# Decay attention: the value product moved to the end of the step, the diagonal block between the second and the third score

## The chip, the cores and the metric

The program runs on one core of one Trainium2 chip. The metric is the device time of one execution in microseconds (us), lower is better. A difference of about 0.2% (2.4 us) is what a measurement of this kernel can tell from no change.

## The reference, cut to what matters

The program is a stack of eight residual layers on 2 x 1024 tokens of width 128. Only the fifth, the attention with a decay, is touched:

```python
def _L1_attn_a_ref(x, W_q, W_k, W_v, W_o, W_down_kv, W_up_k, W_up_v):
    q = x @ W_q
    k = x @ W_k
    v = x @ W_v
    latent_kv = (k + v) @ W_down_kv
    k_rec = heads(latent_kv @ W_up_k)      # 16 heads of 8
    v_rec = heads(latent_kv @ W_up_v)
    scores = einsum('bhqd,bhkd->bhqk', heads(q), k_rec) / sqrt(d)
    decay = exp(-0.01 * abs(t[:, None] - t[None, :]))
    attn = softmax(scores * decay, axis=-1)
    out = einsum('bhqk,bhkd->bhqd', attn, v_rec)
    return merge(out) @ W_o
```

All tokens enter as sequences of 1024, two of them, so each head has 1024 x 1024 scores.

## The kernel before, in words

The order of the work is written out by hand: each engine has its own program (`a1_pe`, `a1_act`, `a1_dve`), and semaphores tie them together. The 32 pairs of sequence and head are done in eight groups of four heads. A group has 16 steps, one for each half of the queries (512) and each tile of 128 keys, so the loop has 128 steps, `T` = 0 to 127.

What one step does:

- TensorE (PE) makes four scores (`scores_pe`, L1014), one for each head, as a 128 x 512 block. They land by turns in two PSUM banks, so a score waits until the exponential two scores before it has emptied its bank (`s_free`). Heads 0 and 2 lie on rows 0 to 63 of the array, heads 1 and 3 on rows 64 to 127; the order is 0, 2, 1, 3.
- ScalarE (ACT) takes the exponential of each (`exp_act`, L1039) into `PT`, which has two buffers.
- PE multiplies `PT` of the step before with the values (`pv_pe`, L1030), once all its exponentials are there.
- Every even step is a diagonal step: 128 of the 512 queries meet their own keys. Its scores are only 384 wide (in one or two pieces); the diagonal block of the four heads is made apart in a bank of its own, `D_BANK`. PE makes it one step ahead (`diag_pe`, L981), VectorE (DVE) multiplies it by a table (`fix_dve`, L1054), PE subtracts the maxima in the diagonal step itself (`diag_max_pe`, L994), and ACT takes one exponential of all four (`diag_exp_act`, L1045). Both PE parts are four products of 128 columns, two heads and then the other two; the second two wait until the first two have landed (`dg_even`).
- For a later group, PE makes two units a step (`unit_pe`, L916): the raw scores of 128 queries with 1024 keys, in two halves, into one of two pairs of banks. DVE takes the row maximum of each (`unit_dve`, L926). A unit's banks come free when DVE is through (`p1_free`). The units end after step 115 (`RING` = 116); from then on the scores have four banks.

Every eighth step, `T` = 3, 11, 19 and so on to 115, is a turn: PE transposes 32 collected maxima through `D_BANK` (`maxima_pe`, L935), DVE splits them (`maxima_dve`, L949 and L951), and DMAs bring them into place. In a turn the diagonal block of the next step can only be made after that. Every eighth step, `T` = 8, 16 and so on, ACT also copies the finished half of an output from PSUM (`half_out`, L1050), which waits for the value product of the last step.

PE before runs a step as: first score, half a unit, second score, half a unit, value product of the step before, third score, half a unit, two diagonal products, fourth score, half a unit, two diagonal products. After step 115, PE also has projections (L1071) to do between the steps.

Of the kernel before, what the change touches and what calls it, by code (L numbers as in the profile page):

```python
# [104 lines left out]
def build(nc, W, out):  # L105

    ctx = ExitStack()
    with ctx:
# [996 lines left out]
        def a1_pe(t):  # L1105
            a1_prep_pe(t)
            t.wait_ge(a1_v, 1 + NCH)
            for u in range(LEAD):
                unit_pe(t, u, 0)
                unit_pe(t, u, 1)  # L1110
                if u == NTH + 1:
                    maxima_pe(t, 0)
            diag_pe(t, 0, HEADS[0:2])
            diag_pe(t, 0, HEADS[2:4])
            t.wait_ge(a1_neg, 2)
            for T in range(NSTEP):
                n, s = divmod(T, NS)
                u = LEAD + 2 * T
                turn = TURNS.get(T)

                def unit(k, half):
                    if u < NUNIT:
                        unit_pe(t, u + k, half)

                def diag(heads):
                    if is_diag(T):
                        diag_max_pe(t, T, heads)
                    elif T + 1 < NSTEP:
                        diag_pe(t, T + 1, heads)
                if s % NKT == 0:  # L1130
                    t.wait_ge(pk_m, 64 * (T // NKT + 1))
                if s == 0:
                    t.wait_ge(vg_in, n + 1)
                scores_pe(t, T, 0)
                unit(0, 0)
                scores_pe(t, T, 1)
                unit(0, 1)
                if T >= RING:
                    scores_pe(t, T, 2)
                    scores_pe(t, T, 3)  # L1140
                if T == SIXTH_FREE:
                    t.wait_ge(ln_free, 1 + late_count(LN5[0], 1))
                if T == PROJ_FROM:
                    t.wait_ge(p1_free, NUNIT)
                for c, a in PROJ_PE.get(T, ()):
                    project_pe(t, c, a)
                if T > 0:
                    pv_pe(t, T - 1)
                if T < RING:
                    scores_pe(t, T, 2)  # L1150
                unit(1, 0)
                if turn is None:
                    diag(HEADS[0:2])
                else:
                    maxima_pe(t, turn)
                if T < RING:
                    scores_pe(t, T, 3)
                unit(1, 1)
                if turn is not None:
                    diag(HEADS[0:2])  # L1160
                diag(HEADS[2:4])
                if T == LN5_AT:
                    t.wait_ge(x_ready, 1 + NCH * 4 + 2)
                    center_pe(t, LN5[0], 0, 6, XR)
                if T == LN5_AT + 2:
                    variance_pe(t, LN5[0], 0, 6)
                if T == LAST_SUMS:
                    last_sums_pe(t, 2)
            pv_pe(t, NSTEP - 1)
            last_sums_pe(t, 3)  # L1170
            project_pe(t, 3, 0)
            project_pe(t, 3, 1)
            project_pe(t, 3, 2)
            project_pe(t, 3, LAST)

        def a1_act(a):
            a1_prep_act(a)
            for T in range(NSTEP):
                n, s = divmod(T, NS)
                if T >= 2:  # L1180
                    a.wait_ge(pv_free, T - 1)
                for i in range(GH):
                    exp_act(a, T, i)
                if T == LN5_AT:
                    square_act(a, LN5[0], 0, 6)
                if T == LN5_AT + 2:
                    root_act(a, LN5[0], 0, 6)
                if s == NKT:
                    half_out(a, n, 0)
                if s == 0 and n > 0:  # L1190
                    half_out(a, n - 1, 1)
                if is_diag(T):
                    diag_exp_act(a, T)
                if T == LAST_SUMS:
                    last_inverse_act(a, 2)
            half_out(a, NGRP - 1, 1)
            last_inverse_act(a, 3)

        def a1_dve(v):
            a1_prep_dve(v)  # L1200
            for u in range(LEAD):
                unit_dve(v, u)
                if u == NTH - 1:
                    both_sides_dve(v, 0)
                if u == NTH + 1:
                    maxima_dve(v, 0)
            for T in range(NSTEP):
                n, s = divmod(T, NS)
                u = LEAD + 2 * T
                if is_diag(T):  # L1210
                    fix_dve(v, T)
                if T in TURNS:
                    both_sides_dve(v, TURNS[T])
                if u < NUNIT:
                    unit_dve(v, u)
                if T in TURNS:
                    maxima_dve(v, TURNS[T])
                if u < NUNIT:
                    unit_dve(v, u + 1)
                if s == RECIPROCAL_AT and n > 0:  # L1220
                    v.wait_ge(den_in, 16 * n)
                    v.reciprocal(RS, RS).then_inc(den_r, 1)
# [932 lines left out]
```

## Time and profile before

| | |
|---|---|
| three runs | 1192.64, 1194.77 (median), 1195.42 us |
| the profiled execution's own time | 1193.0 us |
| its span in the trace | 1191.2 us |
| loop of the decay attention, first score to last value product | 308.3 to 705.6 us of the span |
| steps 2 to 115, from the first score of step 2 | from 315.14 us |
| mean granted TensorE clock, whole span | 0.958 of 2.4 GHz |
| busy over the span | PE 88%, DVE 64%, ACT 54%, POOL 16% |

The own time is the span and some 1.8 us around it. PE's matmuls are pipelined, and the trace models their ends; the starts are what can be read. So a stage is read here from the start of one row to the start of the next that needs it.

### The profile page before, as it was taken

The page shows a single profiled execution, that of the slowest core. Times are in us where ns is not written, and L with a number is a line of the kernel's source. Part 1 is how long each engine was busy: PE and PEld are TensorE (multiplying, and loading weights), DVE is VectorE, ACT ScalarE, POOL GpSimd, SP SyncE. Part 2 cuts the span into 40 slices and gives each one's busy share as a digit, 9 for nine tenths or more (in the row PEclk, how much of TensorE's full clock was granted, in tenths as well). Part 3 has the DMA queues.
Part 4 walks back from the last instruction along what each step waited for, and adds up shares of the span by engine and source line. Part 5 has one row for each costly group of instructions (what it writes and reads, how often), then busy time and mean ns, then how long its engine had stood idle before and what let it go on. Part 6 is the DMA issues. An engine that isn't in the chain of part 4 may idle for free.

```text
span 1191.2 us, 14247 instructions
## 1 busy us (share of the span) xinstructions
PE 1049.5 (88%) x5224; PEld 399.8 (34%) x5224; DVE 765.8 (64%) x1234; ACT 645.8 (54%) x1098; POOL 185.8 (16%) x107
## 2 busy tenths in 40 slices
PE   5899998986988888888888999998899757999998
PEld 2233333331233332333333333443333222344343
DVE  2677236279999999989998222015599998983200
ACT  4687455262477777777777653326753464413321
POOL 0222800033000000000000000000064213460000
PEclk9899999996799999999999989999899978999999
DMA  7000000069623032130000000000000000000000
GB/s 255 1 1 1 0 0 1 31 236 290 114 37 61 3 60 42 21 61 4 7 8 3 6 1 0 1 0 1 0 1 0 1 0 1 1 0 1 18 1 18
DMA packets 31194, 38.24 MB, mean 32 GB/s; under 512 B 7964, under 2 KB 22300, under 8 KB 30744
## 3 DMA queue, kind: packets, MB, share of 16 engines
q1 hardware_dynamic: 31128, 37.37, 12.5%
q8 instruction: 41, 0.67, 0.2%
q14 instruction: 25, 0.20, 0.1%
HBM read 23.23 MB, written 13.86 MB: 31 GB/s over the span
## 4 chain that ended last, share of the span: by engine, by line
PE 54%; ACT 15%; DVE 10%; issue 3%; DMA 1%; SPq 1%; DVEq 0%; POOL 0%; ACTq 0%
PE PS L1430 17%; PE PS L1030 11%; ACT arena L1039 8%; PE PS L1014 5%; DVE ffn L926 3%; ACT arena L1045 3%; PE PS L1419 2%; PE PS L1420 2%; PE PS L1439 2%; PE PS L916 1%; PE PS L1071 1%; DVE arena L1653 1%; PE PS L1605 1%; PE PS L981 1%; PE PS L1595 1%
## 5 line engine op out<-in xcount | busy, mean ns | idle before, releaser
L926 DVE CUSTOM_DVE_ANT_0 ffn<-PS,XP 128x1024 bf16<-128x1024 f32 x256 | 304.4, 1217 | 29.8 <-PE PS L916 29.8
L1039 ACT ACTIVATE arena<-PS 128x384 f32<-128x384 f32 (+1 forms) x512 | 252.8, 550 | 126.5 <-PE PS L1014 125.4
L916 PE MATMUL PS<-arena 48*128 48x512 bf16 (+3 forms) x704 | 195.4, 344 | 12.4 <-DMA arena<-scr 7.5
L1014 PE MATMUL PS<-arena 50*128 50x512 bf16 (+3 forms) x640 | 157.7, 322 | 18.4 <-ACT arena L1039 11.6
L1030 PE MATMUL PS<-arena 128*32 128x512 f32 (+1 forms) x1280 | 138.3, 521 | 17.8 <-ACT arena L1045 17.6
L1458 ACT ACTIVATE arena<-PS,w_scl 128x512 f32<-128x512 f32 x64 | 43.7, 687 | 157.6 <-PE PS L1430 157.5
L1430 PE MATMUL PS<-arena,w_h1T 128*128 128x512 f32 x256 | 117.8, 606 | 11.3 <-DVE arena L1468 6.6
L1430 PE MATMUL PS<-arena,w_h2T 128*128 128x512 f32 x256 | 114.9, 594 | 0.0
L1014 PEld LDWEIGHTS PS<-arena 50*128 50x128 bf16 x640 | 44.7, 94 | 153.4 <-ACT arena L1039 140.8
L1653 DVE TENSOR_TENSOR_SCAN arena<-arena 128x512 f32<-128x512 f32 x64 | 83.1, 1299 | 0.1
L1682 POOL TENSOR_TENSOR arena<-arena 128x512 f32<-128x512 f32 x32 | 58.6, 1832 | 154.8 <-DVE arena L1661 154.8
L1430 PEld LDWEIGHTS PS<-arena,w_h1T 128*128 128x128 f32 x256 | 48.8, 194 | 73.1 <-issue 56.5
L1475 DVE SCALAR_TENSOR_TENSOR XR<-PS,w_scl,XR 128x512 f32<-128x512 f32 x8 | 6.0, 750 | 101.1 <-PE PS L1439 101.1
L1430 PEld LDWEIGHTS PS<-arena,w_h2T 128*128 128x128 f32 x256 | 48.1, 190 | 59.4 <-issue 55.3
L916 PEld LDWEIGHTS PS<-arena 48*128 48x128 bf16 x704 | 54.3, 97 | 33.5 <-DVE MX L926 21.6
L1054 DVE TENSOR_TENSOR PS<-PS,w_fixT 128x512 f32<-128x512 f32 x64 | 44.3, 692 | 18.9 <-PE PS L981 18.9
L1644 DVE TENSOR_TENSOR arena<-arena,PS 128x512 f32<-128x512 f32 x64 | 42.8, 669 | 18.0 <-PE PS L1589 17.9
L1451 ACT ACTIVATE arena<-PS,w_scl 128x512 f32<-128x512 f32 x32 | 21.8, 687 | 59.5 <-PE PS L1420 59.5
L1030 PEld LDWEIGHTS PS<-arena 128*32 128x32 f32 x1280 | 31.9, 109 | 58.6 <-issue 49.5
L503 DVE TENSOR_TENSOR arena<-arena 128x896 f32<-128x896 f32 (+1 forms) x40 | 43.9, 1138 | 8.4 <-ACT arena L444 7.9
L877 POOL TENSOR_TENSOR arena<-arena 128x1024 f32<-128x1024 f32 x7 | 16.6, 2368 | 206.7 <-DMA arena<-rscr 206.7
L981 PE MATMUL PS<-arena 48*128 48x128 bf16 x256 | 36.2, 222 | 9.4 <-DVE MH L951 8.1
(219 smaller groups left out, 1538.9 us busy)
## 6 DMA issues: line engine op xcount, KB each, us to landing
arena<-scr SPq DMA_DIRECT2D x64, 192.0 KB, 5.8
scr<-arena SPq DMA_DIRECT2D x16, 384.0 KB, 5.3
scr<-arena SPq DMA_DIRECT2D x16, 256.0 KB, 4.7
scr<-arena SPq DMA_DIRECT2D x16, 128.0 KB, 3.1
XP<-xT SPq DMA_DIRECT2D x1, 1024.0 KB, 4.8
w_h1T<-h1T SPq DMA_DIRECT2D x1, 1024.0 KB, 8.1
w_h2T<-h2T SPq DMA_DIRECT2D x1, 1024.0 KB, 8.4
arena<-MH SPq DMA_DIRECT2D x64, 4.0 KB, 1.7
```

What stands on the lines that cost most here:

```text
L503: v.tensor_tensor(e, e, window, ALU.mult).then_inc(a0_masked, 1)
L916: mm = t.matmul(PS[:, bank, k0 - lo:k1 - lo], packed(m, g, v, slice(q * P, (q + 1) * P), KP), packed(m, g, 2 + v, slice(k0, k1), KP), star ...
L926: v.tensor_tensor_reduce(JUNK[:, u % 2, :], PS[:, bank:bank + 2, :].rearrange("p a b -> p (a b)"), STRIP[:, at:at + S], 1.0, -3.0e38, ALU. ...
L981: mm = t.matmul(PS[:, D_BANK, g * P:(g + 1) * P], packed(n, g, 2, cols, KP), packed(n, g, 0, cols, KP), start=(g == 0), stop=False, skip_g ...
L1014: mm = t.matmul(PS[:, score_bank(T, i), at:at + b_ - a_], packed(n, g, 2 + v, slice(kt * P, (kt + 1) * P), KP + MROWS), packed(n, g, v, sl ...
L1030: mm = t.matmul(PS[32 * g:32 * g + 32, O_BANK, q:q + b_ - a_], VG[:, n % 2, kt, g, :], PT[:, T % 2, g, a_:b_], start=(s % NKT == 0 and m = ...
L1039: nc.scalar.activation(PT[:, T % 2, score_head(T, i), a0_:a1_], PS[:, score_bank(T, i), a0_:a1_], ACT.Exp).then_inc(s_free, 1)
L1054: v.tensor_tensor(PS[:, D_BANK, :], PS[:, D_BANK, :], fixT[:], ALU.mult).then_inc(dg_fix, 1)
L1430: mm = t.matmul(PS[:, blk, :], (h1T, h2T)[layer][:, kk * HID1 + blk * P:kk * HID1 + (blk + 1) * P], F1_H[F1_IN[layer][j]][:, kk, :], start ...
L1458: nc.scalar.activation(F1_H[F1_OUT[layer][j]][:, blk, :], PS[:, blk, :], ACT.Gelu, scale=scl[:, s0 + blk:s0 + blk + 1]).then_inc(f1_g, 1)
L1653: v.tensor_tensor_scan(h, h, DBX[:, u % 2, :], 0.0 if c % 2 == 0 else HL[:, n:n + 1], ALU.mult, ALU.add).then_inc(m_st, 1)
L1682: nc.gpsimd.tensor_tensor(s[i - 1], s[i - 1], s[i], ALU.add).then_inc(m_pair, 1)
```

## The change

PE's step becomes: first score, half a unit, second score, half a unit, the four diagonal products, third score, half a unit, fourth score, half a unit, value product of the step before. In a turn the transposition stands where the diagonal products are, and the diagonal products follow the value product, in the turn and in the step after it. DVE multiplies the diagonal block one unit earlier: in the step ahead of the diagonal step, between its two units (in a turn behind both). ACT takes the diagonal's exponential ahead of the copy `half_out`, not behind it.

```diff
@@ a1_pe
                 if T >= RING:
                     scores_pe(t, T, 2)
                     scores_pe(t, T, 3)
+                if turn is not None:
+                    maxima_pe(t, turn)
+                elif T - 1 not in TURNS:
+                    diag(HEADS[0:2])
+                    diag(HEADS[2:4])
+                if T < RING:
+                    scores_pe(t, T, 2)
+                unit(1, 0)
+                if T < RING:
+                    scores_pe(t, T, 3)
+                unit(1, 1)
...
                 if T > 0:
                     pv_pe(t, T - 1)
-                if T < RING:
-                    scores_pe(t, T, 2)
-                unit(1, 0)
-                if turn is None:
+                if T in TURNS or T - 1 in TURNS:
                     diag(HEADS[0:2])
-                else:
-                    maxima_pe(t, turn)
-                if T < RING:
-                    scores_pe(t, T, 3)
-                unit(1, 1)
-                if turn is not None:
-                    diag(HEADS[0:2])
-                diag(HEADS[2:4])
+                    diag(HEADS[2:4])
@@ a1_act
                 for i in range(GH):
                     exp_act(a, T, i)
+                if is_diag(T):
+                    diag_exp_act(a, T)
...
-                if is_diag(T):
-                    diag_exp_act(a, T)
@@ a1_dve
+            fix_dve(v, 0)
             for T in range(NSTEP):
...
-                if is_diag(T):
-                    fix_dve(v, T)
                 if T in TURNS:
                     both_sides_dve(v, TURNS[T])
                 if u < NUNIT:
                     unit_dve(v, u)
                 if T in TURNS:
                     maxima_dve(v, TURNS[T])
+                elif not is_diag(T) and T + 1 < NSTEP:
+                    fix_dve(v, T + 1)
                 if u < NUNIT:
                     unit_dve(v, u + 1)
+                if T in TURNS:
+                    fix_dve(v, T + 1)
```

PE, diagonal step 14, from its second score to its end, before (L1014 score, L916 half a unit, L1030 value product of step 13, L994 diagonal products):

```order
L1014 MATMUL PS<-arena 128x384 [waits s_free]
L916 MATMUL PS<-arena 128x512
L1030 MATMUL PS<-arena 32x512 [waits s_free]
L1030 MATMUL PS<-arena 32x512 x3
L1014 MATMUL PS<-arena 128x384 [waits s_free]
L916 MATMUL PS<-arena 128x512 [waits p1_free]
L994 MATMUL PS<-arena,negb 128x128 [waits dg_fix]
L994 MATMUL PS<-arena,negb 128x128
L1014 MATMUL PS<-arena 128x384 [waits s_free]
L916 MATMUL PS<-arena 128x512
L994 MATMUL PS<-arena,negb 128x128 [waits dg_even]
L994 MATMUL PS<-arena,negb 128x128
```

The same stretch in the change:

```order
L1014 MATMUL PS<-arena 128x384 [waits s_free]
L916 MATMUL PS<-arena 128x512
L994 MATMUL PS<-arena,negb 128x128 [waits dg_fix]
L994 MATMUL PS<-arena,negb 128x128
L994 MATMUL PS<-arena,negb 128x128 [waits dg_even]
L994 MATMUL PS<-arena,negb 128x128
L1014 MATMUL PS<-arena 128x384 [waits s_free]
L916 MATMUL PS<-arena 128x512 [waits p1_free]
L1014 MATMUL PS<-arena 128x384 [waits s_free]
L916 MATMUL PS<-arena 128x512
L1030 MATMUL PS<-arena 32x512 [waits s_free]
L1030 MATMUL PS<-arena 32x512 x3
```

The value product has gone from behind the second score to behind the fourth, and the four diagonal products now stand together where it was. In an odd step the same holds with L981 for L994.

PE, the turn of step 11, from the transposition (L935) to the first score of step 12, before:

```order
L935 MATMUL PS<-w_ident,MXD 32x128 [waits dg_free,m_c]
L1014 MATMUL PS<-arena 128x512 [waits s_free]
L916 MATMUL PS<-arena 128x128
L916 MATMUL PS<-arena 128x384
L981 MATMUL PS<-arena 128x128 [waits m_l,dg_free]
L981 MATMUL PS<-arena 128x128
L981 MATMUL PS<-arena 128x128 [waits dg_even]
L981 MATMUL PS<-arena 128x128
L1014 MATMUL PS<-arena 128x128 [waits s_free]
```

The same stretch in the change:

```order
L935 MATMUL PS<-w_ident,MXD 32x128 [waits dg_free,m_c]
L1014 MATMUL PS<-arena 128x512 [waits s_free]
L916 MATMUL PS<-arena 128x512 [waits p1_free]
L1014 MATMUL PS<-arena 128x512 [waits s_free]
L916 MATMUL PS<-arena 128x128
L916 MATMUL PS<-arena 128x384
L1030 MATMUL PS<-arena 32x256 [waits dg_free,s_free]
L1030 MATMUL PS<-arena 32x256 x7
L981 MATMUL PS<-arena 128x128 [waits m_l,dg_free]
L981 MATMUL PS<-arena 128x128
L981 MATMUL PS<-arena 128x128 [waits dg_even]
L981 MATMUL PS<-arena 128x128
```

The diagonal products still close the turn, but now with the value product right ahead of them, and the transposition stands one score earlier.

ACT, step 8, its four exponentials and what follows, before (L1050 is the copy, L1045 the diagonal's exponential):

```order
L1039 ACTIVATE arena<-PS 128x384 [waits s_s] x3
L1050 COPY arena<-PS 128x512 [waits pv_free]
L1045 ACTIVATE arena<-PS 128x4x128 [waits dg_m]
L1039 ACTIVATE arena<-PS 128x512 [waits s_s,pv_free]
L1039 ACTIVATE arena<-PS 128x512 [waits s_s] x3
```

In the change:

```order
L1039 ACTIVATE arena<-PS 128x384 [waits s_s] x3
L1045 ACTIVATE arena<-PS 128x4x128 [waits dg_m]
L1050 COPY arena<-PS 128x512 [waits pv_free]
L1039 ACTIVATE arena<-PS 128x512 [waits s_s,pv_free]
L1039 ACTIVATE arena<-PS 128x512 [waits s_s] x3
```

The copy and the diagonal's exponential have changed places.

## Rows read from the trace of the kernel before

**Rows 1.** The page's busy times, and the chain of waits of 415 to 450 us by line

```profile
PE 1049.5 (88%) x5224; PEld 399.8 (34%) x5224; DVE 765.8 (64%) x1234; ACT 645.8 (54%) x1098; POOL 185.8 (16%) x107
by line: PE PS L1030 35.6%; ACT arena L1039 26.1%; PE PS L1014 14.5%; ACT arena L1045 7.5%; issue 5.5%; PE PS L916 3.9%; PE PS L981 3.2%; DVE MH L949 1.7%; DVE MH L951 1.7%; PE PS L935 1.3%; ACT arena L1050 0.3%; DVEq L947 0.1%
```

**Rows 2.** Stretches: us; busy PE, PEld, DVE, ACT, POOL (count); PE clock, DMA share, GB/s

```profile
428.40:452.40 24.00, 20.97 (x201) 7.44 (x197) 21.82 (x41) 17.82 (x37) 2.37 (x1) 1.00 0.12 21
310.00:315.00 5.00, 5.00 (x29) 1.55 (x27) 3.32 (x6) 2.88 (x7) 0.00 (x0) 0.50 0.85 142
```

**Rows 3.** Timeline of PE, steps 38 to 40: start, us, what, [idle before <-releaser]

```profile
424.10 1.06 PE L1030 MATMUL PS<-arena 128*32 128x512 f32 x8
425.10 0.33 PE L1014 MATMUL PS<-arena 50*128 50x384 bf16 x1
...
425.33 0.27 PE L994 MATMUL PS<-arena,negb 50*128 50x128 bf16 x2
...
425.66 0.28 PE L994 MATMUL PS<-arena,negb 50*128 50x128 bf16 x2
426.01 0.39 PE L1014 MATMUL PS<-arena 50*128 50x512 bf16 x1
...
426.39 0.39 PE L1014 MATMUL PS<-arena 50*128 50x512 bf16 x1
...
426.97 1.07 PE L1030 MATMUL PS<-arena 128*32 128x512 f32 x8 [0.19 <-ACT arena L1045]
427.97 0.39 PE L1014 MATMUL PS<-arena 50*128 50x512 bf16 x1
...
429.53 0.33 PE L1014 MATMUL PS<-arena 50*128 50x384 bf16 x1
...
429.85 1.07 PE L1030 MATMUL PS<-arena 128*32 128x512 f32 x8
```

**Rows 4.** Timeline of ACT, steps 38 and 40

```profile
425.47 0.87 ACT L1039 ACTIVATE arena<-PS 128x384 f32<-128x384 f32 x2 [0.83 <-PE PS L1014]
426.23 0.60 ACT L1045 ACTIVATE arena<-PS 128x512 f32<-128x512 f32 x1
...
431.98 0.59 ACT L1050 COPY arena<-PS 128x512 f32<-128x512 f32 x1
432.44 0.63 ACT L1045 ACTIVATE arena<-PS 128x512 f32<-128x512 f32 x1
```

**Rows 5.** Timeline of PE: second scores of steps 41, 43, 45; turn 43's diagonal block

```profile
432.15 0.39 PE L1014 MATMUL PS<-arena 50*128 50x512 bf16 x1
...
438.35 0.39 PE L1014 MATMUL PS<-arena 50*128 50x512 bf16 x1
...
441.38 0.56 PE L981 MATMUL PS<-arena 48*128 48x128 bf16 x3 [0.52 <-DVE MH L951]
441.72 0.23 PE L1014 MATMUL PS<-arena 50*128 50x128 bf16 x1
...
444.65 0.39 PE L1014 MATMUL PS<-arena 50*128 50x512 bf16 x1
```

**Rows 6.** Timeline of PE and DVE: a unit's last product, and its maximum on DVE

```profile
428.31 0.38 PE L916 MATMUL PS<-arena 48*128 48x512 bf16 x1
428.73 1.22 DVE L926 CUSTOM_DVE_ANT_0 ffn<-PS,XP 128x1024 bf16<-128x1024 f32 x1 [0.28 <-PE PS L916]
```

**Rows 7.** Timeline of PE and ACT, step 124: diagonal products, and the exponential waiting on them

```profile
694.99 0.62 PE L994 MATMUL PS<-arena,negb 50*128 50x128 bf16 x4
695.65 0.60 ACT L1045 ACTIVATE arena<-PS 128x512 f32<-128x512 f32 x1 [4.03 <-PE PS L994]
```

**Rows 8.** Timeline of PE: first scores of steps 1 and 2

```profile
310.50 0.63 PE L1014 MATMUL PS<-arena 50*128 50x512 bf16 x1
...
315.14 0.28 PE L1014 MATMUL PS<-arena 50*128 50x256 bf16 x1
```

**Rows 9.** Timeline of PE, behind the units: the value product of step 120

```profile
679.13 1.06 PE L1030 MATMUL PS<-arena 128*32 128x512 f32 x8 [0.64 <-ACT arena L1045]
```

## The prediction

> **What bounds the kernel now.** First the page's busy times and the chain of waits over a few steps of the loop [rows 1]: PE is busy 88% of the span, yet in the loop the chain runs through value products (L1030, 36%), exponentials of ACT (L1039, 26%) and scores (L1014, 15%). It hops between PE and ACT, so neither engine's busy sum is the bound; the hops are. Second the busy times of a stretch of eight steps [rows 2]: 24.0 us, of which DVE works 21.8 and ACT 17.8, with PE's clock at 1.00. DVE is the engine with least to spare, and 21.8 us for eight steps is what the loop could fall to if only DVE counted. Third the timeline of PE [rows 3] and of ACT [rows 4], to see which wait ends last.
>
> The loop has one circle on PE. The third score goes out (425.10), ACT takes exponentials three and four, which frees the two banks for the next step's first (426.01) and second score (426.39), and then comes the value product (426.97), which must end before the next third score (427.97). From third score to next second score it is 426.39 - 425.10 = 1.29 us where the scores are 384 wide (behind an even step) and 429.53 - 427.97 = 1.56 us where they are 512 wide [rows 3]. From second score to value product it is 429.85 - 429.53 = 0.32 us if nothing is missing. But behind an even step it is 426.97 - 426.39 = 0.58: the product waits for the diagonal's exponential (0.19 us of idle, released by L1045), because ACT takes that behind exponential four (425.47, then 426.23 [rows 4]). From value product to third score it is 427.97 - 426.97 = 1.00. Sum of two steps: 1.29 + 0.58 + 1.00 + 1.56 + 0.32 + 1.00 = 5.75, against 432.15 - 426.39 = 5.76 read directly [rows 3, 5].
>
> Two things come on top. Where ACT copies an output half, the copy (431.98) stands ahead of the diagonal's exponential (432.44) [rows 4], and the pair of steps takes 438.35 - 432.15 = 6.20, 0.44 more. A pair with a turn takes 444.65 - 438.35 = 6.30, 0.54 more [rows 5].
>
> **The change, part by part.**
>
> *Value product to the end of the step.* No instruction is added or removed. The circle is turned by half a step: now first score, its exponential, third score (same bank), and fourth score behind exponential two; then the value product, then the next first score. The gaps are the same kind as in the rows: first to fourth score 1.29 (even) or 1.56 (odd), fourth score to value product 0.32, value product to next score 1.00 [rows 3]. What falls away is the wait: the value product now belongs to the step before, whose diagonal exponential is a whole step old. Two steps: 1.29 + 1.56 + 2 x 1.32 = 5.49. That is 5.76 - 5.49 = 0.27 less a pair; steps 2 to 115 are 57 pairs: **-15.4 us**. The diagonal's exponential (about 0.5 us of ACT's time until the next can start) now lies beside the value product, in which ACT waited 0.83 us before [rows 4]. If that cover were gone, its 0.5 us would come back in each pair.
>
> *The diagonal block between second and third score.* PE waits there for exponential one, so the four products fill a gap. They start some 0.45 us behind the first score (an estimate: second score and half a unit stand ahead), the second two follow 425.66 - 425.33 = 0.33 later [rows 3], and PE is past them 0.1 later, at 0.9. The third score is due at 426.01 - 425.10 = 0.91 in an even step [rows 3], later in an odd one. Even a third score 0.2 late costs nothing, since the fourth waits for its own exponential until 1.29 or 1.56. I take 0; the far end is 0.1 a step, 11 us.
>
> *DVE's table product one unit earlier.* In the odd step it stands between the two units. DVE's units come in 0.42 us behind their last product [rows 6]; the load of DVE is unchanged, 21.8 in what becomes 23.2 us for eight steps. PE's half unit with the third score needs the unit before it off its banks; by the same sums it is, 0.1 us ahead. I take 0. The cover is DVE's spare time, about 0.3 us a pair; if DVE were late by more, PE would wait for `p1_free` and carry the fourth score behind it.
>
> *Copy behind the diagonal's exponential.* It now waits for the last value product, which ends 0.07 us behind the next first score's start, and then stands in front of that score's exponential. Between 0 and the present 0.44; the copy would end about 0.1 to 0.2 too late for it, so I take 0.2. Gain 0.24 in each of 14: **-3.4 us**. The denominators on SP's queue start later by less than a step, of six that they have.
>
> *Turns.* The diagonal products stand behind the value product, in the turn and in the step after it, where nothing else waits: each adds what the row of a turn shows from the block's start to the next score, 441.72 - 441.38 = 0.34 [rows 5]. And in the step after the turn ACT's exponential of the block comes late: 0.66 behind the products' start [rows 7], so 0.32 behind the next first score, where it holds that score's exponential until about 0.8 instead of 0.42: 0.37. Together 1.05, against 0.54 now: +0.51 in each of 15 turns: **+7.7 us**. Bounds: 0.34 (only one block shows) to 2.
>
> *Begin of the loop.* The first steps run at half clock: 0.50 (1.2 GHz of 2.4) from 310 to 315 us [rows 2], and step 1 lasts 315.14 - 310.50 = 4.64 us [rows 8] instead of 2.88. The first value product now comes half a step later. Between 0 and one more such step, 1.76; I take the middle, **+0.9 us**. The Trainium skill ("TensorE: Matmul & The Clock Gate", section "What's actually happening") has it that the slow clock is the default state and activity releases it. The trace agrees so far: 0.50 under the thin stream ahead of the loop, 1.00 in it. By that rule alone the term would stand at its upper end, 1.8.
>
> *Behind the units (steps 116 to 127).* PE is the bound there, with its projections, and its work is the same. Waits like the 0.64 us for the diagonal's exponential in step 121 [rows 9] go. Between -2 and 0: **-0.8 us**.
>
> **Sum:** -15.4 - 3.4 + 7.7 + 0.9 - 0.8 = -11.0 us, on the profiled execution's 1193.0: **1182.0 us**. The median of the three runs stands 1.8 above that execution; the range allows for it.
>
> **The rivals.**
>
> *DVE becomes the bound at once (faster still).* If the turns cost nothing more than now and every gap closes, the loop falls towards DVE's 21.8 us for eight steps [rows 2]: 14.25 x (24.0 - 21.8) = 31 us less at the most, 1162; half of it, 1177, lies in my range. For it: DVE is the fullest engine. Against it: PE's circle of 5.49 a pair is longer than DVE's work. Chance of under 1174: 0.06.
>
> *Nothing gained.* The gap between second and third score is not as empty as I think: the diagonal products, now with nothing between their two halves, hold the third and fourth score by 0.1 us a step. Then 114 x 0.1 eats the 11 us: 1193. Against it: the slack of 0.2 above. Chance 0.07.
>
> *The turn breaks the rhythm (slower).* In the turn and the step after it the diagonal block and its exponential are in series with everything: value product, four products, DVE's table product behind both units, four products, ACT's exponential, and only then the next step's first exponential; the odd step after it then needs the block's bank back before its own diagonal products, which now stand ahead of its third score. If this costs 2.5 us a turn instead of 1.05, the 15 turns lose 22 us more: 1204. It decides from 1.05 + 11.0 / 15 = 1.8 us a turn. For it: the waits are real, and the engines are in order. Against it: by the rows each link has its time worked out above. Chance 0.08.
>
> *The change does not do what it says.* The order on PE shows that it does; no chance is kept for it.
>
> **How the numbers follow.** My forecast, faster by 3 to 19 us, has 0.79; with the rival of DVE that makes faster by over 0.2% (2.4 us, about what a measurement can tell) 0.85. Within 0.2% is the second rival, 0.07, slower the third, 0.08. The range of 8 in 10 is 1174 to 1191: below 1174 the turns would have to be free and DVE nearly the bound; above 1191 most of the rivals two and three lie, and the unknown ends (diagonal products, begin of the loop, the median's 1.8 us) are inside.
>
> **What would show it.** In the profile after: a plain pair of steps at 5.5 us instead of 5.76; no idle time of PE before L1030 released by L1045 in the loop, and instead idle time before third and fourth scores released by L1039; DVE's 21.8 us in some 23.2; pairs with a copy at about 5.7; the turn and the pair after it together about 1.05 above plain ones. Wrong it would be if idle time before a score or half a unit is released by DVE (L926) in most steps, if the third score starts right at the end of the diagonal products with no wait for ACT, or if the clock in the loop falls under 1.00.

## The result, and the profile after

The changed kernel takes **1189.91 us** (median of 20 runs, 1185.37 to 1195.72), the kernel before in the same comparison 1194.14 us (20 runs, 1191.09 to 1195.63): ratio 0.9967, 95% interval 0.9952 to 0.9981. It is 4 us faster, where 12 were forecast; the time lies inside the range. Its profiled execution took 1186.92 us, 6.1 less than the one of before. That difference can be laid out stage by stage, from starts of rows in the two traces:

| stage | before | after | difference | forecast |
|---|---|---|---|---|
| up to the loop's first score | 308.33 | 309.18 | +0.85 | none |
| steps 0 and 1 (first score to that of step 2) | 6.81 | 7.68 | +0.87 | +0.9 |
| steps 2 to 115 | 343.16 | 337.40 | **-5.76** | **-11.1** |
| step 116 to the end of the last value product | 47.32 | 46.87 | -0.45 | -0.8 |
| behind the loop, to the span's end | 485.58 | 483.97 | -1.6 | none |

So the miss lies in the 114 steps of the steady loop. The busy times of a stretch of eight steps of it, with one turn and one copy, in the columns of [rows 2]:

```profile
421.11:444.76 23.65, 21.69 (x200) 7.30 (x197) 22.26 (x40) 18.07 (x37) 2.37 (x1) 1.00 0.42 74
```

Eight steps take 23.65 us against 24.00 [rows 2], still at a granted clock of 1.00, and DVE has 1.4 us to spare. Busy times of the whole span have hardly moved from [rows 1] (PE 1055.0, DVE 767.9, ACT 649.0 us): the gain is all waiting time. Next the timeline of PE, steps 38 (first score at 424.07) to 40 (429.68), left of it start and us:

```profile
424.07 0.33 PE L1014 MATMUL PS<-arena 50*128 50x384 bf16 x1
...
424.40 0.65 PE L994 MATMUL PS<-arena,negb 50*128 50x128 bf16 x4
425.04 0.33 PE L1014 MATMUL PS<-arena 50*128 50x384 bf16 x1
...
425.42 0.33 PE L1014 MATMUL PS<-arena 50*128 50x384 bf16 x1
...
425.74 1.06 PE L1030 MATMUL PS<-arena 128*32 128x512 f32 x8
426.74 0.39 PE L1014 MATMUL PS<-arena 50*128 50x512 bf16 x1
...
428.37 0.39 PE L1014 MATMUL PS<-arena 50*128 50x512 bf16 x1
...
428.68 1.06 PE L1030 MATMUL PS<-arena 128*32 128x512 f32 x8
429.68 0.33 PE L1014 MATMUL PS<-arena 50*128 50x384 bf16 x1
```

The order is the one that the diff asks for: the four diagonal products (424.40) stand in the gap between second and third score. The value product (425.74) starts 0.32 us behind the fourth score (425.42), and the next first score 1.00 behind that (426.74); both gaps are those of the forecast. The 0.19 us of idle time for the diagonal's exponential [rows 3] are gone. The groups of idle time show it for the whole program: 17.8 us stood before L1030 in the kernel before, and now none (last column; first the row of before, then that of the change):

```profile
L1030 PE MATMUL PS<-arena 128*32 128x512 f32 (+1 forms) x1280 | 138.3, 521 | 17.8 <-ACT arena L1045 17.6 <-ACT arena L1039 0.2
L1030 PE MATMUL PS<-arena 128*32 128x512 f32 (+1 forms) x1280 | 138.1, 522 | 0.0
```

But from first to fourth score it is 425.42 - 424.07 = 1.35 us in the even and 428.37 - 426.74 = 1.63 in the odd step. The forecast had 1.29 and 1.56. Sum of two steps: 1.35 + 1.63 + 2 x 1.32 = 5.62 us, and not 5.49. Where the 0.06 us of each step come in is seen on ACT (timeline, steps 38 to 41):

```profile
424.50 1.79 ACT L1039 ACTIVATE arena<-PS 128x384 f32<-128x384 f32 x4 [0.73 <-PE PS L1014]
426.18 0.59 ACT L1045 ACTIVATE arena<-PS 128x512 f32<-128x512 f32 x1
427.22 2.16 ACT L1039 ACTIVATE arena<-PS 128x512 f32<-128x512 f32 x4 [0.45 <-PE PS L1014]
...
431.80 0.59 ACT L1045 ACTIVATE arena<-PS 128x512 f32<-128x512 f32 x1
432.49 0.59 ACT L1050 COPY arena<-PS 128x512 f32<-128x512 f32 x1
...
437.56 0.59 ACT L1045 ACTIVATE arena<-PS 128x512 f32<-128x512 f32 x1
```

ACT idles now ahead of the first exponential (0.73 and 0.45 us), and this one starts 424.50 - 424.07 = 0.43 us behind its score in the even step and 427.22 - 426.74 = 0.48 in the odd. Before, ACT idled ahead of the third exponential, and that followed its score by 425.47 - 425.10 = 0.37 [rows 3, 4]. The diagonal's exponentials, one in each even step, serve as a ruler: 431.80 - 426.18 = 5.62 is a plain pair, 437.56 - 431.80 = 5.76 one with a copy (432.49).

### The profile page after: what moved, and what is told of

It reads as the page before. It is cut to its first block, busy times and chain, and to the rows that moved or that the text cites. A ratio compares the mean times of both kernels' runs of the same rounds, so it can differ in the third digit from the quotient of the medians.

```text
span 1185.1 us, 14237 instructions
## 1 busy us (share of the span) xinstructions
PE 1055.0 (89%) x5214; PEld 395.7 (33%) x5224; DVE 767.9 (65%) x1234; ACT 649.0 (55%) x1098; POOL 187.4 (16%) x107
## 4 chain that ended last, share of the span: by engine, by line
PE 59%; ACT 11%; DVE 10%; issue 3%; DMA 1%; SPq 1%; ACTq 0%; DVEq 0%
PE PS L1434 17%; PE PS L1030 11%; PE PS L1014 8%; ACT arena L1039 6%; DVE ffn L926 3%; PE PS L994 2%; PE PS L1443 2%; PE PS L916 2%; PE PS L1423 2%; DVE arena L1657 2%; PE PS L1424 2%; PE PS L1071 1%; DVE arena L1648 1%; PE PS L1609 1%; PE PS L1599 1%
## 5 line engine op out<-in xcount | busy, mean ns | idle before, releaser
L1039 ACT ACTIVATE arena<-PS 128x384 f32<-128x384 f32 (+1 forms) x512 | 248.9, 544 | 103.7 <-PE PS L1014 101.0
L916 PE MATMUL PS<-arena 48*128 48x512 bf16 (+3 forms) x704 | 185.6, 345 | 13.0 <-DMA arena<-scr 8.1
L1014 PE MATMUL PS<-arena 50*128 50x512 bf16 (+3 forms) x640 | 157.5, 323 | 16.9 <-ACT arena L1039 11.3
L1030 PE MATMUL PS<-arena 128*32 128x512 f32 (+1 forms) x1280 | 138.1, 522 | 0.0
L1014 PEld LDWEIGHTS PS<-arena 50*128 50x128 bf16 x640 | 43.0, 95 | 144.9 <-ACT arena L1039 127.3
L916 PEld LDWEIGHTS PS<-arena 48*128 48x128 bf16 x704 | 50.7, 97 | 36.0 <-DVE MX L926 21.0
L503 DVE TENSOR_TENSOR arena<-arena 128x896 f32<-128x896 f32 (+1 forms) x40 | 43.9, 1138 | 8.5 <-ACT arena L444 8.0
L1045 ACT ACTIVATE arena<-PS 128x512 f32<-128x512 f32 x64 | 38.3, 598 | 17.7 <-PE PS L994 17.7
L1472 DVE SCALAR_TENSOR_TENSOR arena<-PS,w_scl,arena 128x512 f32<-128x512 f32 x32 | 23.8, 747 | 30.6 <-ACT arena L1455 30.6
```

Source lines behind the costliest of these rows:

```text
L503: v.tensor_tensor(e, e, window, ALU.mult).then_inc(a0_masked, 1)
L916: mm = t.matmul(PS[:, bank, k0 - lo:k1 - lo], packed(m, g, v, slice(q * P, (q + 1) * P), KP), packed(m, g, 2 + v, slice(k0, k1), KP), star ...
L1014: mm = t.matmul(PS[:, score_bank(T, i), at:at + b_ - a_], packed(n, g, 2 + v, slice(kt * P, (kt + 1) * P), KP + MROWS), packed(n, g, v, sl ...
L1030: mm = t.matmul(PS[32 * g:32 * g + 32, O_BANK, q:q + b_ - a_], VG[:, n % 2, kt, g, :], PT[:, T % 2, g, a_:b_], start=(s % NKT == 0 and m = ...
L1039: nc.scalar.activation(PT[:, T % 2, score_head(T, i), a0_:a1_], PS[:, score_bank(T, i), a0_:a1_], ACT.Exp).then_inc(s_free, 1)
```

## The experiments

Two questions stood: where the 0.06 us of each step come from, and why runs of the change spread by 10 us. For the first, theory A was ACT's second wait at the first exponential, theory B the rows of the array that neighbouring products share. For the second, the theory was time at half clock at the loop's begin, its rival a difference in the steady loop. What the turns and the diagonal block's place are worth was measured beside them.

Eleven runs were made in three groups; the kernel before ran beside each group, with medians of 1193.59, 1193.81 and 1193.8 us. The edits shown are against the changed kernel. "Eight steps" is a stretch as above, with one turn and one copy.

**The change once more.** No edit.

> The changed kernel itself, once more, for a second profile beside the first. In the first its plain pair of steps lasts 5.62 us, not 5.49, and its 20 executions spread over 10 us (1185.4 to 1195.7) where those of before spread over 4.5, with a lower mean clock in the slower ones. Theory: steps 2 to 115 are the same in every execution (eight steps in 23.65 us) and the spread is time at half clock (1.2 GHz) outside them. Rival: the loop itself changes its rhythm from execution to execution, and then eight steps here are not 23.65 where the whole time differs from 1186.9 by more than 2 us.

Median 1187.54 us (1186.64 to 1194.25, 6 runs), ratio 0.9951 [0.9938, 0.9964]. The profiled execution was the one of 1194.25 us, 7.3 longer than the first profile, and eight steps of its steady loop are the same 23.65. The difference is at the begin of the loop. The diagonal's exponentials on ACT of steps 0, 2, 4, 6 and 8, first profile of the change:

```profile
312.70 0.60 ACT L1045 ACTIVATE arena<-PS 128x512 f32<-128x512 f32 x1
319.50 0.60 ACT L1045 ACTIVATE arena<-PS 128x512 f32<-128x512 f32 x1
326.52 0.60 ACT L1045 ACTIVATE arena<-PS 128x512 f32<-128x512 f32 x1 [1.12 <-PE PS L994]
...
337.20 0.59 ACT L1045 ACTIVATE arena<-PS 128x512 f32<-128x512 f32 x1
```

The same of this second profile, and a stretch of it (columns as in [rows 2]):

```profile
312.60 0.60 ACT L1045 ACTIVATE arena<-PS 128x512 f32<-128x512 f32 x1
319.39 0.60 ACT L1045 ACTIVATE arena<-PS 128x512 f32<-128x512 f32 x1
330.30 0.60 ACT L1045 ACTIVATE arena<-PS 128x512 f32<-128x512 f32 x1 [2.31 <-PE PS L994]
...
345.14 0.60 ACT L1045 ACTIVATE arena<-PS 128x512 f32<-128x512 f32 x1
```

```profile
320.00:330.00 10.00, 9.88 (x62) 2.65 (x60) 6.33 (x14) 3.92 (x8) 0.00 (x0) 0.50 0.26 53
```

Up to step 2 both go alike; by step 8 the second is 345.14 - 337.20 = 7.9 us later. Its clock stays at 0.50 (1.2 GHz) until about 343.8, 34.5 us behind the loop's first score, with PE busy 9.88 of 10 us in the stretch shown. In the first profile it rose at about 318.7, 9.5 us behind it:

```profile
320.00:330.00 10.00, 8.95 (x93) 3.25 (x89) 9.29 (x19) 6.77 (x15) 0.00 (x0) 1.00 0.41 78
```

So these two executions differ by how long the loop's begin runs at half clock. For the others only the mean clock of the whole span is on record, and it goes with the time: of the 20 runs of the change, those under 1187 us have 0.958 to 0.961, those above 1192 us 0.949 to 0.954. The runs of before beside the experiments have 0.954 to 0.960.

**ACT's second wait taken away.** ACT holds the first exponential of each step for two things: its score (`s_s`), and the value product two steps back (`pv_free`), which has read the buffer that the exponential writes. That second wait is implied by the first: in the rows of PE, that value product stands ahead of the first score in every step (425.74 and 426.74 above), and ACT waits for the score anyway.

```diff
 n, s = divmod(T, NS)
-if T >= 2:
-    a.wait_ge(pv_free, T - 1)
 for i in range(GH):
     exp_act(a, T, i)
```

> The changed kernel without ACT's wait for the value product two steps back ahead of the first exponential (PE issues that product ahead of the first score, so the wait for the score covers it). Theory A: this second wait, which now stands at the instruction on which ACT comes out of its idle time, is what makes the first score to its exponential 0.43 and 0.48 us instead of the 0.37 and 0.42 of the third score before: without it 0.37 and 0.42, the plain pair 5.50, eight steps 23.2, the whole 7 us less. Theory B (it is the array's rows 0 to 63, or the first score's place behind the value product): nothing changes, 5.62 and 23.65.

1181.06 us (1178.72 to 1182.85, 4 runs), ratio 0.9902 [0.9887, 0.9918]: 6.5 us less than the change beside it. Timelines of PE (first scores of two steps) and of ACT (the exponentials that follow them, and the end of eight steps):

```profile
422.66 0.33 PE L1014 MATMUL PS<-arena 50*128 50x384 bf16 x1
...
425.28 0.39 PE L1014 MATMUL PS<-arena 50*128 50x512 bf16 x1
```

```profile
423.03 1.79 ACT L1039 ACTIVATE arena<-PS 128x384 f32<-128x384 f32 x4 [0.67 <-PE PS L1014]
424.72 0.59 ACT L1045 ACTIVATE arena<-PS 128x512 f32<-128x512 f32 x1
425.70 2.16 ACT L1039 ACTIVATE arena<-PS 128x512 f32<-128x512 f32 x4 [0.39 <-PE PS L1014]
...
430.21 0.60 ACT L1045 ACTIVATE arena<-PS 128x512 f32<-128x512 f32 x1
...
448.00 0.59 ACT L1045 ACTIVATE arena<-PS 128x512 f32<-128x512 f32 x1
```

From score to exponential it is now 0.37 and 0.42 us, and the plain pair takes 430.21 - 424.72 = 5.49: the forecast's figure to the digit. Where the 0.06 us stood is seen in the chain of waits of the change (start, us, what):

```profile
427.16 0.02 ACTq L1038
...
427.22 0.61 ACT arena L1039
```

With two waits, the wait for the score (L1038) is an instruction of its own on ACT, and the exponential starts 0.06 us behind it. The change has 126 such instructions, and so has the kernel before, where in the steady loop ACT idles ahead of them in the step behind a turn alone; without the second wait there is none. In the chain of the change the value product ends at 426.81 and the score at 427.14, so the second wait held nothing by itself.

Eight steps take 448.00 - 424.72 = 23.28 us, 0.37 less than in the change and not 0.48: the step behind a copy and the one behind the late exponential of a turn gain nothing, as ACT does not idle there. 14.25 x 0.37 = 5.3 us. No row gives the rest of the 6.5 to the wait. In the profiled execution, the clock stayed at 1.00 behind the units, where it fell to 0.50 in that of the change (684 to 691 us), and the stretch from step 116 to the last value product took 43.9 us instead of 46.9. The kernel with the old start further down shows the same 43.9, and its edit does not touch that stretch.

**Other rows of the array.** For theory B, the heads here go in the order 1, 3, 0, 2, and the units are swapped to match:

```diff
-HEADS = (0, 2, 1, 3)
+HEADS = (1, 3, 0, 2)
...
-return m, 2 * pair + 1 - k % 2, KH * hf + k // 2
+return m, 2 * pair + k % 2, KH * hf + k // 2
...
-start=(g == 0)
+start=(g == HEADS[0])
```

> The changed kernel with the heads on rows 64 to 127 scored first (order 1, 3, 0, 2) and the units' rows exchanged with them. Theory B, rows 0 to 63 take 0.06 us longer to reach ACT: first score to its exponential 0.37 and 0.42, plain pair 5.50, 7 us less. Theory A: 0.43 and 0.48 as in the change, 5.62, no difference.

1187.53 us (2 runs), ratio 0.9951 [0.9933, 0.997]; a plain pair takes 5.62 as in the change. This theory falls.

**The step after a turn.** In the change it makes its diagonal block behind the value product. Here the block is made ahead of it, two products behind each half unit:

```diff
 unit(1, 0)
+if T - 1 in TURNS:
+    diag(HEADS[0:2])
 scores_pe(t, T, 3)
 unit(1, 1)
+if T - 1 in TURNS:
+    diag(HEADS[2:4])
...
-if T in TURNS or T - 1 in TURNS:
+if T in TURNS:
     diag(HEADS[0:2])
     diag(HEADS[2:4])
```

> The changed kernel with the diagonal products of the step after a turn ahead of the value product, two behind the third score and two behind the fourth, not behind the value product. By the working of the prediction a turn costs 1.05 us in three parts: 0.34 in the turn, 0.34 in the step after it, 0.37 through the late exponential of the block. Theory: the last two parts go but for 0.1, so eight steps fall from 23.65 to 23.05, 15 turns make 9 us. Rival: the block's exponential, now in time, is not what held the step behind, and only 0.34 a turn goes (5 us).

1176.52 us (1174.1 to 1183.94, 6 runs), ratio 0.9865 [0.9841, 0.9889]: 11 us less than the change beside it. In the change the step after the turn looks like this on PE (its first score at 441.42, the next step's at 444.45) and on ACT:

```profile
441.42 0.23 PE L1014 MATMUL PS<-arena 50*128 50x128 bf16 x1
...
443.10 1.06 PE L1030 MATMUL PS<-arena 128*32 128x512 f32 x8
444.10 0.57 PE L994 MATMUL PS<-arena,negb 50*128 50x128 bf16 x3
444.45 0.39 PE L1014 MATMUL PS<-arena 50*128 50x512 bf16 x1
```

```profile
444.76 0.60 ACT L1045 ACTIVATE arena<-PS 128x512 f32<-128x512 f32 x1 [1.12 <-PE PS L994]
445.26 2.16 ACT L1039 ACTIVATE arena<-PS 128x512 f32<-128x512 f32 x4
449.83 0.60 ACT L1045 ACTIVATE arena<-PS 128x512 f32<-128x512 f32 x1
```

ACT idles 1.12 us for the four products, and the next first exponential (445.26) comes 0.81 us behind its score. The turn's pair takes 444.76 - 437.56 = 7.20 and the next one 449.83 - 444.76 = 5.07: 12.27 - 2 x 5.62 = 1.03 us above two plain pairs. With the edit (timeline of ACT, the pair with the turn and the one behind it):

```profile
411.65 0.59 ACT L1045 ACTIVATE arena<-PS 128x512 f32<-128x512 f32 x1
417.63 0.59 ACT L1045 ACTIVATE arena<-PS 128x512 f32<-128x512 f32 x1
423.33 0.60 ACT L1045 ACTIVATE arena<-PS 128x512 f32<-128x512 f32 x1
```

It is 5.98 + 5.70 - 11.24 = 0.44, and no idle time of ACT is left before L1045. 15 x 0.59 = 9 us; the 2 us more that the medians show lie within the intervals.

**The kernel before, profiled again.** Value product, diagonal block, table product and exponential back at their old places.

> The kernel before, for a second profile of it. In its first profile PE's clock goes from 0.50 to 1.00 at 315 us, 6.8 us behind the first score of the loop. In the changed kernel's profiles it came 9.6 us behind it (the first profile) and 34.6 us behind it (the second, 1194.25 us). Theory: the old order of the first steps lifts the clock soon in each execution, so here again at about 7 us behind the first score. Rival: when it rises is chance in both orders, and here it can come 20 us later, with a time some 7 us above the others.

1194.74 us (one run). The clock rises at 314.3, 6.3 us behind the loop's first score. In the first profile of before it rose at 315.0, 6.7 behind it [rows 2, 8]. So both executions seen of before have an early rise, and the runs of before spread by 4.5 us, those of the change by 10.3.

**Old order for the first two steps.** If the order of steps 0 and 1 decided when the clock rises, this would end the long executions:

```diff
+OLD = 2
...
+if T < OLD:
+    if T > 0:
+        pv_pe(t, T - 1)
+    scores_pe(t, T, 2)
+    unit(1, 0)
+    diag(HEADS[0:2])
+    scores_pe(t, T, 3)
+    unit(1, 1)
+    diag(HEADS[2:4])
+    continue
 if turn is not None:
```

> The changed kernel with steps 0 and 1 on PE in the order of before (value product between second and third score, diagonal products behind third and fourth), all else as in the change. Theory: the new order of the first steps is what keeps the clock at half level for longer and by chance; with the old one it rises about 7 us behind the first score, the slow executions of the change go (spread under 5 us), and the median falls from 1187.5 to about 1186. Rival: the order of the first two steps has nothing to do with it; the median stays within 1 us and some executions still take 7 us longer.

1184.55 us (6 runs), ratio 0.9927 [0.9901, 0.9953]; but two of the six took 1191.26 and 1192.33, and in the profile of the latter the clock is 0.50 until 344.9. The theory falls: those two steps alone don't decide it. The other four (1181.79 to 1186.4) lie below the change's usual 1187, but the two intervals overlap.

**Both edits that gained.** No second wait, and the step after the turn in the new order.

> The changed kernel with both edits: no second wait of ACT ahead of the first exponential, and the diagonal products of the step after a turn ahead of the value product. If the two are independent, eight steps take 23.65 - 0.48 - 0.59 = 22.6 us and the whole 1187.5 - 6.5 - 11 = 1170. Rival: DVE, with 21.8 us of work for eight steps, or half units waiting for its banks, holds the loop first; then eight steps stay above 22.8.

**1173.8 us** (1170.97 to 1175.67, 5 runs), ratio 0.9833 [0.9816, 0.9851]: 20 us less than the kernel before, and the best version found. Eight steps (columns as in [rows 2]):

```profile
430.00:452.63 22.63, 21.05 (x198) 7.21 (x197) 21.86 (x41) 18.07 (x38) 2.77 (x2) 1.00 0.02 5
```

22.63 us, as expected, and DVE works 21.86 of them. The whole is 4 us above what was expected, with a begin of the loop that varies. With the old order for steps 0 and 1 as a third edit:

> Both edits and the old order of steps 0 and 1. If all are independent, about 1 us under the kernel with both edits, and no slow executions.

1176.82 us (1172.47 to 1177.64, 4 runs), ratio 0.9862 [0.9845, 0.9879]: no gain over the two.

**The value product's move alone.** Diagonal products and a turn's transposition stand on PE at the places of before, and on DVE `fix_dve(v, T)` stands again at the head of the diagonal step. As in the change, the diagonal products of a turn follow the value product, and ACT takes the diagonal's exponential ahead of the copy:

```diff
-if turn is not None:
-    maxima_pe(t, turn)
-elif T - 1 not in TURNS:
-    diag(HEADS[0:2])
-    diag(HEADS[2:4])
...
 unit(1, 0)
+if turn is not None:
+    maxima_pe(t, turn)
+else:
+    diag(HEADS[0:2])
 scores_pe(t, T, 3)
 unit(1, 1)
+if turn is None:
+    diag(HEADS[2:4])
...
-if T in TURNS or T - 1 in TURNS:
+if T in TURNS:
     diag(HEADS[0:2])
     diag(HEADS[2:4])
```

> The changed kernel with the diagonal products (two behind the third score, two behind the fourth) and DVE's table product (at the head of the diagonal step) back at the places of before; the value product stays at the end of the step, in a turn the diagonal products still follow it. It tells what the diagonal block's new place is worth. Theory: in a plain step nothing, or 0.1 a step more for the second two products ahead of the value product (plain pair 5.62 to 5.82); in the step after a turn the products now stand ahead of the value product, so a turn costs about 0.45 and not 1.04. Eight steps 23.1 to 23.8. Rival: with the old places DVE's table product comes too late for the diagonal products, and a plain pair takes 6 us or more.

1185.74 us (1184.07 to 1196.41, 10 runs), ratio 0.9945 [0.9926, 0.9964]. Timeline of ACT, five even steps:

```profile
424.24 0.59 ACT L1045 ACTIVATE arena<-PS 128x512 f32<-128x512 f32 x1
430.03 0.59 ACT L1045 ACTIVATE arena<-PS 128x512 f32<-128x512 f32 x1
...
435.98 0.59 ACT L1045 ACTIVATE arena<-PS 128x512 f32<-128x512 f32 x1
442.09 0.59 ACT L1045 ACTIVATE arena<-PS 128x512 f32<-128x512 f32 x1
447.89 0.59 ACT L1045 ACTIVATE arena<-PS 128x512 f32<-128x512 f32 x1
```

A plain pair takes 430.03 - 424.24 = 5.79, with a copy 5.95, with a turn 6.11 (every other turn 6.19), and the one behind a turn 5.80. Eight steps: 23.65, as in the change, or 23.73 with the longer turn. So the new places together give 5.79 - 5.62 = 0.17 us in the plain pair and 0.19 in the one with a copy, and take 12.27 - (6.11 + 5.80) = 0.36 back in the two pairs of the turn, or 0.28: over the steady loop, this part of the change comes to under 1 us. One of the ten runs took 1196.41 us at a mean clock of 0.949, so a long execution occurs with the diagonal block at its old place too.

**PE kept busy ahead of the loop.** Dummy products, which nothing reads, run ahead of the first unit and behind each of the 26 units that stand ahead of the loop:

```diff
+for i in range(8):
+    t.matmul(PS[:, O_BANK, :], center[:], XR[:, 0:CH], ...)
 for u in range(LEAD):
...
     unit_pe(t, u, 1)
+    t.matmul(PS[:, O_BANK, 0:CH // 2], center[:], XR[:, 0:CH // 2], ...)
```

> The changed kernel with added work on PE that nothing reads: eight products of 512 columns on all 128 rows ahead of the first unit, where PE waits 7.6 us for a DMA, and one of 256 columns behind each of the 26 units ahead of the loop, where DVE sets the pace. Theory: the clock is then at 1.00 when the loop begins, the first steps run at full clock, and the executions that are 7 us slower go: times within 5 us of each other, median 1184 to 1185. Rival: the slow executions have another cause; the spread stays at 8 us or more although the clock is up when the loop begins. A second rival: the added work is not enough, and the clock is at 0.50 at the loop's begin as before.

1188.24 us (1185.83 to 1190.74, 6 runs), ratio 0.9954 [0.9938, 0.9969]. The clock is 1.00 ahead of the loop, and falls some 5 us behind the loop's begin all the same, for 3 us (two stretches of this kernel, columns as in [rows 2]):

```profile
311.00:316.00 5.00, 3.64 (x32) 1.40 (x31) 5.00 (x8) 3.28 (x8) 0.00 (x0) 1.00 0.81 142
316.00:320.00 4.00, 3.90 (x27) 1.36 (x27) 2.65 (x6) 1.99 (x5) 0.00 (x0) 0.57 0.00 0
```

None of the six took 7 us more than another, the spread is 4.9 us; but the run of the change beside the first group had one such execution in six, so six are too few to call them gone. The median, forecast at 1184 to 1185, did not fall: the first unit came 2.8 us later (280.58 against 277.77) and the loop 2.4 (311.58 against 309.18), and by step 8 half of that was won back (diagonal's exponential at 338.40 against 337.20). The same dummies in the best version:

> The same added work in the kernel with both edits (no second wait of ACT, diagonal products of the step after a turn ahead of the value product). Theory: 1 to 2 us under that kernel's 1173.8, and a spread under 4 us. Rival as above.

1174.79 us (5 runs), ratio 0.9835 [0.9814, 0.9856]: no gain over 1173.8. Four of the runs lie between 1169.9 and 1176.32 us; the fifth took 1724.17 at a mean clock of 0.554, was not profiled, and is left out of the ratio. Without it the median is 1173.5; no row tells what that execution met.

## Why the prediction was right in sign and wrong in size

The direction, the mechanism and most terms held. One term was mis-sized, and one bound was too narrow.

**The plain pair: the term that failed.** Forecast -15.4 us from 5.76 to 5.49; it came to 5.62, so 57 x 0.14 = -8.0. The forecast said that the circle's gaps are of the same kind as in the rows, and took first to fourth score from the third score to the next second one [rows 3]. That carried over the latency of an exponential that waits for its score alone (0.37 us) to one that has a second wait. As long as ACT came to the first exponential without a pause, that wait hid behind work; now ACT comes to it out of idle time, and its 0.06 us stand in PE's circle in both steps of a plain pair. Taking the wait away gave the 5.49. The profile of before held the row, in the one step where ACT idles there. Behind a turn, the first score at 441.72 [rows 5] has its exponential 442.15 - 441.72 = 0.43 us behind it; the third score of the same step, in the same pieces, 443.73 - 443.36 = 0.37 (ACT, PE, ACT):

```profile
442.15 0.87 ACT L1039 ACTIVATE arena<-PS 128x384 f32<-128x384 f32 x2 [0.66 <-PE PS L1014]
...
443.36 0.23 PE L1014 MATMUL PS<-arena 50*128 50x128 bf16 x1
...
443.73 0.49 ACT L1039 ACTIVATE arena<-PS 128x384 f32<-128x384 f32 x1 [0.70 <-PE PS L1014]
```

The value product that this step's wait names had ended at about 440.0, before ACT fell idle at 441.49: a wait long satisfied costs the 0.06 us too.

The Trainium skill ("Perfetto Trace Analysis", section "Identifying Dependency Chains") notes that an instruction which waits on several engines may get semaphore instructions of its own put ahead of it. The trace agrees: it is the L1038 of the chain above, 0.06 us ahead of the exponential.

**The copies: better than forecast.** 5.76 - 5.62 = 0.14 above a plain pair, against 0.2 forecast and 0.44 before: -4.2 us where -3.4 stood.

**The turns: held.** 1.03 us above two plain pairs against 1.05, and by the links named: turn and following step 0.36 longer each (438.12 to 441.42 and 441.42 to 444.45 against 2.94 and 2.67), and the exponential 0.33 late (0.81 instead of 0.48). +7.4 us. With the plain pairs and the copies that makes -4.8 of the -5.76 measured in steps 2 to 115; these rows do not tell the other 1.0 us. The forecast saw the turns rightly as the price of the change; that they could be made cheap was found by the experiment.

**The begin of the loop: right in one execution, its bound wrong.** In the first profile it is +0.87 against +0.9. But the upper end was one more step at half clock, 1.76, and the second profile has half clock for 25 us longer than the first, some 8 us of time. The prediction set beside this term a sentence of the Trainium skill ("TensorE: Matmul & The Clock Gate", section "What's actually happening"), that activity releases the slow clock, by which the term would be 1.8. Before the change, PE was already busy 5.00 of 5.00 us at 0.50 [rows 2]; in the second profile it was busy 9.88 of 10, and the clock stayed at 0.50 for 34.5 us behind the loop's begin. So the measurement decides: 8 us and not 1.8, with PE at work nearly throughout. The median gained less than the profiled execution: that execution of the change, one of the four with the highest mean clock (0.961), lies 3.0 us under its median, the one of before 1.1 under its own, and 6.1 - 1.9 is the 4.2 us of the medians.

**Behind the units:** -0.45 against -0.8, inside its bounds; but with the clock at 1.00 throughout this stretch takes 43.9 us (the run without the second wait), so -0.45 confirms nothing. **Nothing forecast:** the loop began 0.85 us later, and what stands behind it was 1.6 shorter. Executions differ by as much without an edit there: the first score stands at 308.03 to 309.69 us in the kernels that leave the part ahead of the loop alone, and the two profiles of the kernel before differ by 2.2 us behind it (485.6 and 487.8).

**The edits costed at nothing.** The third score starts 0.97 us behind the first (425.04 - 424.07), not held by the diagonal products (424.40), and the fourth waits for its own exponential: 0 held. DVE's table product one unit earlier: in steps 2 to 115 PE's waits are these (us in total, times, longest; profile of the change, waits on PE), none of them for DVE: 0 held.

```profile
PE PS L1014 <- ACT arena L1039: 10.1, 42, 0.3
PE PS L981 <- ACT arena L1045: 3.5, 14, 0.3
```

**The rivals.** DVE as the bound did not come in the change, but the best version is near it, 21.86 of 22.63. That nothing is gained fell, though half of the gain was missing, by another mechanism: not the diagonal products, but ACT's second wait and, in the median, time at half clock. That the turn breaks the rhythm fell; it would have had to cost 1.8 us.

## What to carry to other kernels

When a wait is moved to another place, take the latency from the row of the instruction that will stand there, with all its semaphores, and drop a wait that another engine's order already implies: here taking one such wait away gave 6.5 us in the median, some 5 of them in the steady loop, where the change had gained 4.2 in all. Price the exceptional steps of a loop by themselves and give them an order of their own: 15 turns held 9 us. Where a stretch runs at half clock, one profile is not the median; read the clock of two executions before a bound is set.

## What was not expected of the hardware

A second wait on ACT, even one long satisfied, cost 0.06 us where ACT comes out of idle time (0.37 to 0.43 and 0.42 to 0.48 us from score to exponential), as the first then stands in an instruction of its own. The granted clock stayed at 0.50 for 9.5 us behind the loop's begin in one execution of the change and for 34.5 us in another, with the same order of the same work and PE busy 8.64 of the 9.6 us of the one and 9.88 of 10 us in the other; in two of the kernel before it rose after 6.3 and 6.7 us. Behind the units it fell to 0.50 for 7 us in some executions and not in others, which is worth 3 us. Neither the order of the first two steps nor dummy work ahead of the loop settled what decides it: that stays open.
